# A delta-rule attention block with mixture of experts: the second batch's score product and decay product moved next to the first's, and the load of the inversion lanes moved up

## The chip, the cores and the metric

One Trainium2 chip, one of its cores. The metric is the device time of one launch in microseconds: the median of the timed runs. A profile of one execution stands beside it; its span is the time from the first to the last instruction of that execution.

## What is computed

Input x is 8 sequences of 256 tokens with 256 features. The first layer, cut to what matters:

```
xn = layernorm(x);  q, k, v, z = xn @ W_qkvz            (16 key heads, 32 value heads, 128 wide)
q, k, v = silu(causal depthwise conv, 4 taps);  q, k normalised;  beta = sigmoid(b), g = decay
for each token t:   S = S * exp(g_t);  S += k_t (beta_t (v_t - k_t S))^T;   o_t = q_t S
x = x + (rmsnorm(o) * (1 + norm_w) * silu(z)) @ W_out
```

The second layer adds a mixture of 8 experts (top 1, hidden 352) and a shared expert. The change touches the first layer alone.

## The kernel before, in words

The recurrence over tokens is computed in chunks of 128 tokens, two to a sequence. Within a chunk it becomes matrix products: scores of the keys (and queries) against the keys, multiplied by decays, and the inverse of a 128x128 triangular matrix. That inverse is built from the inverses of its 32x32 diagonal blocks, which GpSimd computes by forward substitution, and from products that join them.

**The stream.** There are 16 passes (one key head with its two value heads each) of 4 items (two batches, that is two sequences, each). `run_stream` calls one `slot(it)` per item, on each engine, with two slots ahead of the first item and two behind the last. A slot works on several items at once: in the names of the code `it` is the item being finished, `before` the item one earlier, and `i1`, `i2`, `i3` are the items one, two and three later. Five functions named `slot`, one per engine, write the order of the work out by hand; each engine does its list strictly in that order, and semaphores tie them together. SyncE (SP) and ScalarE also issue DMAs from their lists.

**TensorE's slot** (L657) begins with `phase0(it, 0)` (L527; its products are at L534). It waits for the diagonal blocks that VectorE has transposed into X. Then come `phase4(before, 1)`, `step1(i2, 0)`, `phase1(it, 0)`, `phase5(before, 1)`, `project_out(before, 0)` (L645), `kq_tile(i3, 0)` (L456, project at L430), `phase2`, `phase6`, `step1(i2, 1)`, `v_tile(i1, 0)`, `phase3`, `phase7`, `kq_tile(i3, 1)` and so on, to `k_sums(i3)`, eight products of one column.

`step1(it, bi)` (L516) computes the scores of one batch into banks 2 and 3 (L522, L524), the same two banks for both batches. It waits for `a_ab` at 2*bi: the second batch's product waits until VectorE has read the first batch's scores. `kq_tile(i3, 1)` waits for `kq_cv`, that is until the convolution taps of the first tile are done; `z_tile(it, 0)` (L497) waits for those of the second.

**VectorE's slot** (L1203): `decayed(it, bi)` (L1077, product at L1089) multiplies one batch's scores by the decays in E, out of banks 2 and 3 into AB, in two instructions. Further functions there: `add_output` (L1162), which frees bank 4 for `phase7(before, 1)`, `taps_kq` (L1101) and `taps_v` (L1108) with the taps at L1094, `scaled_v`, `weights_z` in one slot of four, and near the end `diagonal_blocks(i1)` (L1193): three transposes (L1201) from Y to X, which wait for the Y loads.

**ScalarE's slot** (L931): `norms` (L780) forms the norms of i2's keys and queries; its last instruction (L794) waits for `o_rq`, VectorE's reading of the old value. `decays` (L796) makes the factors E by four exponentials a batch. `gates_in` (L809) issues the load of GB. `tap_kq` (L827) starts each tile's taps, `silu_kq` (L839) needs a function table load, `square_o` (L924) squares outputs. `lanes_in(i2)` (L817) issues the load of AL, the 32x32 blocks laid out for GpSimd; it waits until the stores of those blocks have landed (`l_st`).

**The chain of one item.** `decayed(i2, 1)` is the second half of the item's AB. SP's `blocks_out` (L343) waits for it and stores the diagonal blocks to `a_blocks` in memory, four DMAs. `lanes_in` loads them as AL. GpSimd's `invert` (L1335) does 31 dependent steps (L1350, L1354). SP's `inverses_in` (L356), a slot later, stores the result to `x_blocks`, waits for it (`l_sx`), and loads Y with four DMAs. `diagonal_blocks` transposes, and `phase0` of the slot after that uses it. SP's slot does, after weights, `blocks_out(i2)` and then `inverses_in(i1)`; GpSimd's does `masks(i3)`, `clear_x10(before)`, `invert(i2)`.

Of the kernel before, what the change touches and what calls it, by code (L numbers as in the profile page):

```python
# [80 lines left out]
def wait(eng, signal, of, k):  # L81
    value = signal.value(of, k)
    if not isinstance(value, int) or value > 0:
        eng.wait_ge(signal.sem, value)
# [14 lines left out]
def block_kernel(nc, x, Wkq, Wv, Wz, Wo, cwkq, cwv, Wba, dt_bias, A_log, norm_w, Wg, W1, W3, W2, sw1, sw3, sw2,  # L99
                 out, g_dram, xd_dram, oe_dram, a_dram, x_dram):  # L100
    with ExitStack() as ctx:
# [189 lines left out]
        with nc.Block() as block:  # L291
# [121 lines left out]
            def _(pe):  # L413
# [42 lines left out]
                def kq_tile(it, ct):  # L456
                    if not it.live:
                        return
                    if ct == 0:
                        wait(pe, lo_kq, it.n, 1)  # L460
                        wait(pe, b_ln, it, 0)
                        if it.at(-5).live:
                            wait(pe, o_sum, it.at(-5), 1)
                    else:
                        wait(pe, kq_cv, it, 1)
                    project(bank[0], wkq, 1 - ct, it).then_inc(kq_pe.sem, 1)
# [49 lines left out]
                def step1(it, bi):  # L516
                    if not it.live:
                        return
                    b = 2 * (it.s % 2) + bi
                    wait(pe, kq_si, it, 2)  # L520
                    wait(pe, a_ab, it, 2 * bi)
                    mm(bank[2][:, :], KQ[:, b, 1, 0:P], KQ[:, b, :, :].rearrange("p a t -> p (a t)"),  # L522
                       start=True, stop=True)
                    mm(bank[3][:, 0:S], KQ[:, b, 1, P:S], KQ[:, b, :, P:S], start=True, stop=True)\  # L524
                        .then_inc(a_pe.sem, 1)
# [119 lines left out]
                def project_out(it, bi):  # L645
                    if not it.live:
                        return
                    b = batch(it, bi)
                    wait(pe, wo_sc, it.n, 2)
                    wait(pe, z_mul, it, bi + 1)  # L650
                    for c in range(2):
                        for v in range(2):
                            ins = mm(bank[4][:, c * D:(c + 1) * D], zs[:, v, b * S + c * P:b * S + (c + 1) * P],  # L653
                                     wo[:, v, :], start=(v == 0), stop=(v == 1))
                    ins.then_inc(op_pe.sem, 1)

                def slot(it):  # L657
                    before, i1, i2, i3 = it.at(-1), it.at(1), it.at(2), it.at(3)
                    phase0(it, 0)
                    phase4(before, 1)  # L660
                    step1(i2, 0)

                    phase1(it, 0)
                    phase5(before, 1)
                    project_out(before, 0)
                    kq_tile(i3, 0)

                    phase2(it, 0)
                    phase6(before, 1)
                    step1(i2, 1)  # L670
                    v_tile(i1, 0)

                    phase3(it, 0)
                    phase7(before, 1)
                    kq_tile(i3, 1)

                    phase4(it, 0)
                    phase0(it, 1)
                    v_transpose(i1, 0)
                    v_tile(i1, 1)  # L680

                    phase5(it, 0)
                    z_tile(it, 0)
                    phase1(it, 1)
                    project_out(before, 1)

                    phase6(it, 0)
                    phase2(it, 1)
                    v_transpose(i1, 1)
                    z_and_sums(it, before, i3)  # L690

                    phase7(it, 0)
                    phase3(it, 1)
                    k_sums(i3)
# [27 lines left out]
            def _(act):  # L722
# [57 lines left out]
                def norms(it):  # L780
                    if not it.live:
                        return
                    s4 = slice(4 * it.s, 4 * it.s + 4)
                    wait(act, b_bias, it.at(-4), 1)
                    wait(act, kq_ss, it, 1)
                    a(lns[:, :, s4], bank[0][:, 0:8].rearrange("p (a t) -> p a t", a=2), ACT.Ln, bias=epsb[:, 1:2])\
                        .then_inc(b_ln.sem, 1)
                    wait(act, b_ln, it, 1)
                    wait(act, r_1, it.at(-4), 2)
                    a(nk[:, s4], lns[:, 1, s4], ACT.Exp, scale=0.5).then_inc(b_nk.sem, 1)  # L790
                    wait(act, op_ev, it.at(-4), 4)
                    a(rq[:, s4], lns[:, 0, s4], ACT.Exp, scale=-0.5).then_inc(b_rq.sem, 1)
                    wait(act, o_rq, it.at(-4), 1)
                    a(rq2[:, s4], lns[:, 0, s4], ACT.Exp, scale=-1.0).then_inc(b_rq.sem, 1)  # L794

# [13 lines left out]
                def gates_in(it):  # L809
                    if not it.live:  # L810
                        return
                    wait(act, e_ex, it.at(-2), 8)
                    src = g_dram[2 * it.s:2 * it.s + 2, bass.ds(2 * it.n, 2), :].rearrange("b v t -> b (v t)")
                    act.dma_start(GB[:, it.s % 2, :, :].rearrange("p (b v) t -> p b (v t)", b=2),
                                  src.partition_broadcast(P)).then_inc(g_in[it.s].sem, 16)
# [115 lines left out]
                def slot(it):  # L931
                    before, i1, i2, i3 = it.at(-1), it.at(1), it.at(2), it.at(3)
                    norms(i2)
                    take_d0(before, 1)
                    decays(i2, 0)

                    decays(i2, 1)
                    gates_in(i3)
                    if it.s == 0:
                        weights_z(it.n)  # L940

                    tap_kq(i3, 0)
                    take_y10(it, 0)
                    take_u64(it, 0)
                    take_d1(before, 1)

                    tap_v(i1, 0)
                    take_y3(it, 0)
                    silu_kq(i3, 0)
                    square_o(before, 1)  # L950
                    tap_kq(i3, 1)
                    square_kq(i3, 0)
                    lanes_in(i2)

                    take_d0(it, 0)
                    silu_v(i1, 0)
                    tap_v(i1, 1)

                    silu_kq(i3, 1)
                    square_kq(i3, 1)  # L960
                    silu_z(it, 0)
                    if it.s == 0:
                        weights_kq(it.n + 1)

                    take_d1(it, 0)
                    take_y10(it, 1)
                    take_u64(it, 1)
                    silu_v(i1, 1)
                    silu_z(it, 1)
                    if it.s == 2:  # L970
                        weights_v(it.n + 1)

                    square_o(it, 0)
                    take_y3(it, 1)
                    if i3.live:
                        nc.scalar.preload_act_table_set(EXP_SET)
# [28 lines left out]
            def _(dve):  # L1005
# [197 lines left out]
                def slot(it):  # L1203
                    before, i1, i2, i3 = it.at(-1), it.at(1), it.at(2), it.at(3)
                    bias_j(i2)
                    add_squares(it.at(-2))
                    take_u32(it, 0)
                    add_heads(before, 0)
                    gated(before, 0)

                    take_x10(it, 0)
                    take_r1(before, 1)
                    decayed(i2, 0)
                    add_output(before, 0)

                    taps_kq(i3, 0)
                    scaled_v(it, 0)
                    decayed(i2, 1)
                    if it.s == 0:
                        weights_z(it.n)  # L1220

                    taps_v(i1, 0)

                    taps_kq(i3, 1)
                    take_u32(it, 1)
                    add_heads(before, 1)
                    gated(before, 1)

                    take_r1(it, 0)
                    take_x10(it, 1)  # L1230
                    taps_v(i1, 1)
                    add_output(before, 1)

                    diagonal_blocks(i1)
                    if it.s == 0:
                        weights_kq(it.n + 1)
                    if it.s == 2:
                        weights_v(it.n + 1)

                    scaled_v(it, 1)  # L1240
                    if it.s == 0:
                        weights_o(it.n)
# [555 lines left out]
```

## Time and profile before

| what | us |
|---|---|
| timed runs, median of 3 | 2304.74 |
| lowest and highest of them | 2289.74, 2308.17 |
| the profiled execution, its own time | 2287.83 |
| span of the profiled execution | 2286.1 |
| TensorE busy in the span | 2076.7 |
| VectorE, ScalarE, GpSimd busy | 1489.4, 1249.9, 1317.4 |
| mean granted clock of TensorE in the span, share of full speed | 0.949 |

The profiled execution is 1.7 us longer than its span, and lies at the low end of the timed runs. All times in the rows are from the span's start. The stream of slots lasts from some 50 us to some 2050 us of the span; ahead of it are layer norm and gates, behind it the second layer.

### The profile page before, as it was taken

The numbers are of one execution on the slowest core, as the hardware profiler recorded it, in microseconds if no ns is written. First come the engines' busy times: TensorE is split into PE (matmuls) and PEld (weight loads), VectorE is DVE, ScalarE is ACT, GpSimd is POOL, SyncE is SP. The second block draws the span as 40 slices with busy tenths as digits, with TensorE's granted clock in tenths as the row PEclk, the third lists the DMA queues.
The fourth block names the chain that finished last, engine by engine and source line by source line (L and its number), as shares of the span: only waits on it lengthen the run. The fifth ranks groups of instructions, "written<-read, shape, count | busy, mean of one in ns | idle before, by whom it ended". The sixth has DMA issues, their size and how long they took to land. (4 is left out here: it accounts for less than half of the span.)

```text
span 2286.1 us, 42386 instructions
## 1 busy us (share of the span) xinstructions
PE 2076.7 (91%) x13240; PEld 1522.5 (67%) x13240; DVE 1489.4 (65%) x2867; ACT 1249.9 (55%) x2731; POOL 1317.4 (58%) x4301
## 2 busy tenths in 40 slices
PE   5599999999999999999999999999999999985894
PEld 2367766777667777777677777677676767774473
DVE  5476776667676667777767677776667777644211
ACT  4466665566556556666665666666565566531121
POOL 2566666666666566666666666666566666630202
PEclk8799999999999999999999999999999999996997
DMA  3222222232222222222222222222222222103124
GB/s 102 61 61 52 60 54 56 52 66 51 53 57 52 57 61 58 55 61 57 55 52 64 55 53 56 56 58 56 59 60 53 55 64 52 42 19 113 55 89 135
DMA packets 267710, 138.80 MB, mean 61 GB/s; under 512 B 215168, under 2 KB 233568, under 8 KB 267360
## 3 DMA queue, kind: packets, MB, share of 16 engines
q1 hardware_dynamic: 240368, 65.31, 12.9%
q10 hardware_dynamic: 25584, 66.59, 10.5%
q0 software_dynamic: 1536, 4.20, 0.6%
q8 instruction: 108, 1.77, 0.3%
q14 instruction: 114, 0.93, 0.1%
HBM read 110.62 MB, written 25.43 MB: 60 GB/s over the span
## 5 line engine op out<-in xcount | busy, mean ns | idle before, releaser
L1350 POOL TENSOR_TENSOR tmpL<-AL,XL 128x60 f32<-128x60 f32 (+24 forms) x1984 | 569.4, 287 | 520.9 <-DMA AL<-a_blocks 370.4
L1354 POOL TENSOR_TENSOR XL<-XL,tmpL 128x60 f32<-128x60 f32 (+24 forms) x1984 | 579.4, 292 | 155.3
L1094 DVE SCALAR_TENSOR_TENSOR cbuf<-bank,ckq,cbuf 128x510 f32<-128x510 f32 (+2 forms) x384 | 286.7, 746 | 93.4 <-ACT cbuf L836 83.1
L1201 DVE STREAM_TRANSPOSE X<-Y 32x256 f32<-32x256 f32 x192 | 83.4, 434 | 349.5 <-DMA Y<-x_blocks 345.4
L1094 DVE SCALAR_TENSOR_TENSOR cbuf<-bank,cv,cbuf 128x510 f32<-128x510 f32 (+2 forms) x384 | 286.1, 745 | 14.1 <-ACT cbuf L863 3.0
L653 PE MATMUL bank<-wo,zs 128*128 128x256 f32 x1024 | 249.4, 386 | 2.0 <-DVE zs L1159 1.9
L1089 DVE TENSOR_TENSOR AB<-E,bank 128x1024 f32<-128x1024 f32 (+1 forms) x256 | 231.7, 946 | 8.2 <-ACT E L806 7.0
L653 PEld LDWEIGHTS bank<-wo,zs 128*128 128x128 f32 x1024 | 184.4, 190 | 27.5 <-issue 2.1
L430 PE MATMUL bank<-xnT,wkq 128*128 128x512 f16 x768 | 189.2, 383 | 0.6 <-DVE cbuf L1094 0.6
L430 PE MATMUL bank<-xnT,wv 128*128 128x512 f16 x768 | 186.6, 379 | 0.0
L836 ACT ACTIVATE cbuf<-bank,ckq 128x512 f32<-128x512 f32 x128 | 87.9, 687 | 175.9 <-PE bank L430 174.8
L534 PE MATMUL bank<-AB,X 128*64 128x64 f32 x1024 | 92.6, 238 | 87.9 <-DVE X L1201 87.9
L863 ACT ACTIVATE cbuf<-bank,cv 128x512 f32<-128x512 f32 x128 | 88.0, 687 | 136.4 <-PE bank L430 136.4
L601 PE MATMUL bank<-AB,D 128*128 128x256 f32 x512 | 160.1, 394 | 0.6 <-ACT D L922 0.6
L522 PE MATMUL bank<-KV 128*128 128x512 f32 x256 | 155.1, 692 | 3.0 <-DVE AB L1089 3.0
L880 ACT ACTIVATE zs<-bank 128x512 f32<-128x512 f32 x128 | 76.3, 596 | 126.0 <-PE bank L637 122.6
L534 PEld LDWEIGHTS bank<-AB,X 128*64 128x64 f32 x1024 | 74.2, 145 | 100.2 <-DVE X L1201 92.3
L804 ACT ACTIVATE E<-GB,biasJ 128x256 f32<-128x256 f32 x256 | 127.1, 496 | 17.5 <-DVE biasJ L1074 14.5
L637 PE MATMUL bank<-xnT,wz 128*128 128x512 f16 x384 | 135.4, 380 | 0.0
L922 ACT ACTIVATE D<-bank 128x256 f32<-128x256 f32 x128 | 49.0, 383 | 147.0 <-PE bank L591 145.5
L430 PEld LDWEIGHTS bank<-xnT,wkq 128*128 128x128 f16 x768 | 75.5, 99 | 74.3 <-issue 3.9
L430 PEld LDWEIGHTS bank<-xnT,wv 128*128 128x128 f16 x768 | 75.1, 98 | 70.2
(183 smaller groups left out, 4285.6 us busy)
## 6 DMA issues: line engine op xcount, KB each, us to landing
AL<-a_blocks ACTq DMA_DIRECT2D x64, 512.0 KB
GB<-g_rows ACTq DMA_DIRECT2D x63, 512.0 KB, 4.8
a_blocks<-AB SPq DMA_DIRECT2D x256, 32.0 KB, 1.6
x_blocks<-XL SPq DMA_DIRECT2D x64, 128.0 KB, 6.4
Y<-x_blocks SPq DMA_DIRECT2D x256, 32.0 KB, 2.0
AB<-in_W SPq DMA_DIRECT2D x12, 352.0 KB, 4.0
wst<-in_Wkq SPq DMA_DIRECT2D x16, 256.0 KB, 2.6
wst<-in_Wv SPq DMA_DIRECT2D x16, 256.0 KB, 2.5
```

What stands on the lines that cost most here:

```text
L430: ins = mm(out_, w[:, wh, kc, cols], xnT[:, xh, kc, blk * 512:(blk + 1) * 512], start=(i == 0), stop=(i == len(steps) - 1))
L522: mm(bank[2][:, :], KQ[:, b, 1, 0:P], KQ[:, b, :, :].rearrange("p a t -> p (a t)"), start=True, stop=True)
L534: ins = mm(bank[5][0:64, m * 64:m * 64 + 64], units(X, it, bi)[:, m, 0:64], blocks_of(a_units(it)[:, 4 * bi + m, :], 1), start=True, stop= ...
L601: mm(bank[4][:, v * S:(v + 1) * S], D0[:, bi, v * P:(v + 1) * P], AB[:, 2 * batch(it, bi) + v, 0:S], start=True, stop=False)
L637: ins = mm(bank[1][:, :], w[:, kc, P:2 * P], xnT[:, xh, kc, it.s * 512:(it.s + 1) * 512], start=(i == 0), stop=(i == 5))
L653: ins = mm(bank[4][:, c * D:(c + 1) * D], zs[:, v, b * S + c * P:b * S + (c + 1) * P], wo[:, v, :], start=(v == 0), stop=(v == 1))
L804: a(E[:, bi, v, 0:S], GB[:, it.s % 2, 2 * bi + v, :], ACT.Exp, bias=biasJ[:, v, t:t + 1])\
L863: a(cbuf[:, 1, :, :].rearrange("p b t -> p (b t)"), bank[1][:, :], ACT.Copy, scale=cv[:, vt, 3:4]).then_inc(v_w3.sem, 1)
L1089: v_.tensor_tensor(o, e, kk, ALU.mult).then_inc(a_ab.sem, 1)
L1094: ins = v_.scalar_tensor_tensor(out=c, in0=ps[:, :, 0:S - d], scalar=taps[:, 3 - d:4 - d], in1=c, op0=ALU.mult, op1=ALU.add)
L1350: g_.tensor_tensor(t, a_blk[:, j, j + 1:BLK].unsqueeze(1).to_broadcast([P, k, m]), XL[:, r, 0:k, j].unsqueeze(2).to_broadcast([P, k, m]), ...
L1354: ins = g_.tensor_tensor(o, o, t, ALU.subtract)
```

## The change

Four edits in the hand-written orders, no instruction added or taken away:

- TensorE: `step1(i2, 1)` is issued ahead of `kq_tile(i3, 0)`, not behind `phase6(before, 1)`. `phase0(it, 0)` and `step1(i2, 0)` stay where they are.
- VectorE: `decayed(i2, 1)` follows `decayed(i2, 0)` directly, ahead of `add_output(before, 0)`, `taps_kq(i3, 0)` and `scaled_v(it, 0)`.
- ScalarE: `lanes_in(i2)` follows `silu_kq(i3, 0)` directly, ahead of `square_o(before, 1)`, `tap_kq(i3, 1)` and `square_kq(i3, 0)`.
- ScalarE: the last instruction of `norms` becomes a function of its own, `norm_squares`, called behind `gates_in(i3)`.

```diff
@@ TensorE, slot
                     phase1(it, 0)
                     phase5(before, 1)
                     project_out(before, 0)
+                    step1(i2, 1)
                     kq_tile(i3, 0)
 
                     phase2(it, 0)
                     phase6(before, 1)
-                    step1(i2, 1)
                     v_tile(i1, 0)
@@ ScalarE, norms
                     a(rq[:, s4], lns[:, 0, s4], ACT.Exp, scale=-0.5).then_inc(b_rq.sem, 1)
+
+                def norm_squares(it):
+                    if not it.live:
+                        return
+                    s4 = slice(4 * it.s, 4 * it.s + 4)
                     wait(act, o_rq, it.at(-4), 1)
                     a(rq2[:, s4], lns[:, 0, s4], ACT.Exp, scale=-1.0).then_inc(b_rq.sem, 1)
@@ ScalarE, slot
                     decays(i2, 1)
                     gates_in(i3)
+                    norm_squares(i2)
...
                     silu_kq(i3, 0)
+                    lanes_in(i2)
                     square_o(before, 1)
                     tap_kq(i3, 1)
                     square_kq(i3, 0)
-                    lanes_in(i2)
@@ VectorE, slot
                     decayed(i2, 0)
+                    decayed(i2, 1)
                     add_output(before, 0)
 
                     taps_kq(i3, 0)
                     scaled_v(it, 0)
-                    decayed(i2, 1)
```

## Rows read from the trace of the kernel before

**Rows 1.** Busy time by stretch: start:end and length, then PE, PEld, DVE, ACT, POOL, granted clock, DMA.
```profile
134.65:2013.37 1878.72, 1794.58 (x11929) 1321.33 (x11928) 1332.76 (x2509) 1138.91 (x2507) 1209.39 (x4023) 0.97 0.24 56
1122.18:1154.91 32.73, 30.19 (x196) 22.17 (x197) 22.57 (x44) 18.37 (x40) 20.02 (x67) 0.95 0.21 54
1154.91:1184.58 29.67, 28.88 (x196) 21.17 (x197) 21.52 (x41) 17.91 (x39) 19.38 (x67) 1.00 0.23 58
```
**Rows 2.** Who waited for whom: total us, times, longest.
```profile
DVE X L1201 <- DMA Y<-x_blocks: 345.4, 64, 18.0
...
PE bank L534 <- DVE X L1201: 87.9, 51, 15.0
```
**Rows 3.** Timeline of VectorE: start, us, work, idle before; transposes number 1, 10, 63.
```profile
103.12 1.36 DVE L1201 STREAM_TRANSPOSE X<-Y 32x256 f32<-32x256 f32 x3 [17.96 <-DMA Y<-x_blocks]
...
380.05 1.37 DVE L1201 STREAM_TRANSPOSE X<-Y 32x256 f32<-32x256 f32 x3 [7.26 <-DMA Y<-x_blocks]
...
2011.95 1.37 DVE L1201 STREAM_TRANSPOSE X<-Y 32x256 f32<-32x256 f32 x3 [5.85 <-DMA Y<-x_blocks]
```
**Rows 4.** Timeline of TensorE: start-up, the slot at 1030.12, that at 1122.18, one late.
```profile
56.82 1.10 PE L522 MATMUL bank<-KV 128*128 128x512 f32 x2 [2.04 <-DVE AB L1089]
...
1030.12 0.68 PE L534 MATMUL bank<-AB,X 128*64 128x64 f32 x8
...
1035.74 1.46 PE L430 MATMUL bank<-xnT,wkq 128*128 128x512 f16 x6
...
1038.28 1.02 PE L522 MATMUL bank<-KV 128*128 128x512 f32 x2
...
1042.98 1.46 PE L430 MATMUL bank<-xnT,wkq 128*128 128x512 f16 x6
...
1060.43 0.68 PE L534 MATMUL bank<-AB,X 128*64 128x64 f32 x8 [1.45 <-DVE X L1201]
...
1122.18 0.68 PE L534 MATMUL bank<-AB,X 128*64 128x64 f32 x8 [2.22 <-DVE X L1201]
...
1129.62 1.46 PE L430 MATMUL bank<-xnT,wkq 128*128 128x512 f16 x6
...
1991.30 1.02 PE L522 MATMUL bank<-KV 128*128 128x512 f32 x2
```
**Rows 5.** Timeline of VectorE: start-up, the slot at 1030.12, one late.
```profile
54.85 1.82 DVE L1089 TENSOR_TENSOR AB<-E,bank 128x1024 f32<-128x1024 f32 x2 [4.67 <-ACT E L806]
...
1034.56 1.81 DVE L1089 TENSOR_TENSOR AB<-E,bank 128x1024 f32<-128x1024 f32 x2
1036.28 0.87 DVE L1170 SCALAR_TENSOR_TENSOR xacc<-bank,rq,xacc 128x256 f32<-128x256 f32 x2
1038.03 2.31 DVE L1094 SCALAR_TENSOR_TENSOR cbuf<-bank,ckq,cbuf 128x510 f32<-128x510 f32 x3 [0.88 <-ACT cbuf L836]
...
1040.52 1.81 DVE L1089 TENSOR_TENSOR AB<-E,bank 128x1024 f32<-128x1024 f32 x2
...
1059.01 1.36 DVE L1201 STREAM_TRANSPOSE X<-Y 32x256 f32<-32x256 f32 x3 [5.73 <-DMA Y<-x_blocks]
...
1992.89 1.82 DVE L1089 TENSOR_TENSOR AB<-E,bank 128x1024 f32<-128x1024 f32 x2 [1.04 <-PE bank L524]
```
**Rows 6.** Timeline of ScalarE (ACTq: its DMA issues): an AL load, the slot at 1030.12.
```profile
365.29 0.53 ACTq L825 DMA_DIRECT2D AL<-a_blocks  x1
...
1032.12 0.36 ACTq L814 DMA_DIRECT2D GB<-g_rows  x1
...
1034.48 0.39 ACT L806 ACTIVATE E<-GM,biasJ 128x128 f32<-128x128 f32 x1
...
1043.41 0.63 ACT L845 ACTIVATE KV<-cbuf 128x512 f32<-128x512 f32 x1
...
1045.49 0.53 ACTq L825 DMA_DIRECT2D AL<-a_blocks  x1
```
**Rows 7.** Timeline of SP's DMA issues in the slot at 1030.12.
```profile
1042.42 1.78 SPq L353 DMA_DIRECT2D a_blocks<-AB  x4
```

## The prediction

> **What bounds the kernel now.** I read the busy times and the clock over the whole stream of slots first, then the list of waits, then one slot on each engine. TensorE is busy for 1794.6 of the 1878.7 us from the second slot to the last but one; no other engine passes 1333 [rows 1]. The list of waits shows the one place where it waits: phase 0 (L534), 87.9 us, for VectorE's transposes of Y, which wait for the Y loads themselves, 345 us [rows 2]. So a slot has two bounds of nearly the same length: TensorE's own order, and a chain: decayed blocks, store, AL load (the lanes), 31 steps on GpSimd, store, Y load, three transposes, phase 0 two slots later.
>
> The slot: the transposes start 64 times, and from the first to number 63 there are 62 slots, (2011.95 - 103.12) / 62 = 30.79 us each [rows 3]. The slot from 1030.12 to 1060.43 begins without a wait and ends with one of 1.45 us, so TensorE's own order takes 30.31 - 1.45 = 28.86 us [rows 4]. The mean slot loses 1.93 us, 120 us over 62.
>
> Where do they go? L534 waits 87.9 us, 15.0 of them once at the start [rows 2]: some 70 us. Much of the rest is the clock behind such a wait. The slot at 1122.18 begins behind 2.22 us of waiting and is 7.44 us from phase 0 to its first key/query tile (1129.62); the slot at 1030.12, without a wait, 5.62 us: 1.8 us more [rows 4]. Its granted clock is 0.95, its neighbour's 1.00, though that one too begins behind a wait; and over the stream it is 0.97 [rows 1]. With two levels, 1.2 and 2.4 GHz, 0.97 is 6% of 1879 us at the lower one, which costs some 50 us.
>
> One rule has a say here. The row has TensorE idle for 1878.7 - 1794.6 = 84 us. If this alone were to be had, less 48 us that the change adds below, the result would be 2288 - 36 = 2252 us. The Trainium skill (Perfetto Trace Analysis, Identifying the Most-Contended Engine) says that matmul busy time is a poor measure of how near an engine is to its roofline. The trace bears that out: 30.19 us busy against 28.88 for the same 196 matmuls in two slots [rows 1], the clock being the difference.
>
> **The change part by part.** Times in brackets are from the start of phase 0 in the slot at 1030.12.
>
> *Scores of the second batch ahead of the kq tile.* They write banks 2 and 3, which decayed(i2, 0) is still reading. VectorE ends that at 1034.56 + 1.81 = 1036.37 (6.25), and from such an end to the product that waits for it it is 56.82 - (54.85 + 1.82) = 0.15 us [rows 4, 5]. The scores start at 6.40, while TensorE is free for them at 1035.74 (5.62) [rows 4]. That is a new stall of 0.78 us in every slot. Nothing hides it: TensorE is in order, and all behind it is shifted. 62 x 0.78 = +48 us. Bounds: 0, if the decay were done in time; 0.9, where phase 0 was waited for and the order before it is tighter. I take 0.78, from the slot without a wait, which is what slots are to become.
>
> *decayed(i2, 1) right behind decayed(i2, 0).* From the product's start to its decay's start it is 1992.89 - 1991.30 = 1.59 us [rows 4, 5]. So the decay runs from 6.40 + 1.59 = 8.0 to 9.8; now it ends at 1040.52 + 1.81 (12.2). Behind it on VectorE are add_output (0.87 us, to 10.7) and taps_kq (2.31 us, to 13.0; now 10.2) [rows 5]. For those taps the second kq tile waits; its place is 1042.98 (12.86) [rows 4] + 0.78 = 13.64. So 0.6 us of cover is left, and the cost is nothing; were the cover gone, each 0.1 us would cost 6 us in all. The v taps come some 0.4 us later than with the shift alone, behind which their transposes still have room, but for one slot in four, in which weights_z lies between: 0.2 us, my estimate from these rows, 3 us in all.
>
> *The lanes.* SP issues the stores of a_blocks 0.09 us behind the decay, at 1042.42 [rows 5, 7], and the AL load goes out 3.07 us behind the first of them, at 1045.49 [rows 6]. I read it as this landing that sets it now. After: stores at 9.9, landed at 13.0. lanes_in will stand behind silu_kq(i3, 0), which waits for the taps that end at 13.0 too. ScalarE's sequencer issues DMAs ahead of work still queued for the engine: the GB load stands behind eight exponentials in the program and is issued at 1032.12, while the last of them runs at 1034.48 [rows 6]. So I put the AL load at 13.1, not behind the start of the silu (1043.41, with the shift 14.1, issue at 14.5). In this slot it is at 15.4 now. Bounds: 13.1 and 14.5. The nearer row is that of the other DMA on the same engine, so 13.1.
>
> *What that does to phase 0.* The next transposes belong to the item before, whose x store and Y loads run while this AL load is in flight. From AL load to transposes it is 1059.01 - 1045.49 = 13.5 us, and 380.05 - 365.29 = 14.8 in the longest such case [rows 3, 5, 6]. The transposes take 1.4 us: 13.1 + 13.5 + 1.4 = 28.0, at the longest 29.3, against a slot of 28.86 + 0.78 = 29.64. No wait is left, nor the clock that it lowers, and TensorE's own order is the only bound. What is late next is this order, with 0.3 to 1.6 us to spare. With the load at 14.5 the longest case would wait again, by 1.1 us. GpSimd, busy for 20 us of a slot [rows 1], keeps pace.
>
> *norm_squares later.* The wait for VectorE that it holds no longer stands ahead of take_d0 at the slot's start; but the product behind that (phase 5) has its place behind phases 0, 4, 1 and four scores, and did not wait here [rows 4]. In its new place its input is long there. Nothing either way.
>
> **Sum.** 62 x (30.79 - 29.64) = 71 us saved; less 3 for the slots with weights_z; I add 2, an estimate, for the first AL load and the waits of the last slots. The profiled execution took 2287.8 us, 1.7 us of it around the span: 2287.8 - 70 = 2218 us. The three timed runs are at 2290 to 2308, median 2304.7, so the profiled one was at their low end. I ascribe that scatter to waits and clock, which go, and predict 2220.
>
> **Rivals.** *The new stall lowers the clock.* At 1.8 us a time, as behind phase 0, this costs up to 62 x 1.8 = 112 us: 2330, slower than before; it decides from 39 of the 62 slots on (70 / 1.8). For it: stalls at phase 0 do this. Against: this stall lies between the output projection and the scores, the longest products of the slot, while phase 0 has one-column sums before it and 64-column products behind; and the slot at 1030.12, in which those stand back to back, needs no more than 28.86 us. In a third of the slots: 2257.
>
> *The load goes out behind the silu, or the cover of 0.6 us is gone.* At 14.5 its issue lies on ScalarE between silu and second tap, for whose taps the z product waits with little to spare. Up to 0.4 us a slot is 25, and a wait of 0.1 at phase 0 is 6 more: 2250.
>
> *The load moves, the arrival doesn't.* If x store and Y loads set the transposes by themselves, or GpSimd's rate does, the slot stays at 30.79 and the time at 2288. The mechanism is sharing: the transfers of SP and ScalarE are in flight together, and an earlier AL load only gets in the way of an earlier store. Against it: in both rows the arrival stands 13.5 to 14.8 us behind the AL load [rows 3, 5, 6], and GpSimd has a third of the slot free [rows 1]. The Trainium skill (DMA: Bandwidth & Descriptors, Issuing engines are not separate DMA queues) says that DMAs started by different engines interleave on the same DMA engines. By that rule the arrival follows the AL load, the 13.5 us hold, and the rival gets little; were they independent, phase 0 would have still less to wait for.
>
> **Chances.** Forecast 0.63; load behind the silu or cover gone 0.15; clock low in some slots, still faster, 0.08; low in more than 39, slower, 0.08; no change 0.06. About 1% is what a measurement of this kernel can tell from no change. Faster by over 1%: 0.85 (the first two and most of the third); within 1%: 0.07; slower by more: 0.08. The range goes from 2195, a stall of half its size, to 2275, the second and third case with more of their price.
>
> **What would show it.** Right: the second scores (L522) wait 0.7 to 0.9 us for L1089 in nearly every slot; L534 waits less than 15 us beyond the first; stores of a_blocks near 10 and AL near 13 from phase 0; a granted clock of 0.99 or 1.00 over the stream; transposes 29.6 to 29.8 us apart. Wrong: a low clock behind L522, a wait at the second kq tile or at z, AL near 14.5, or L534 still waiting over 0.5 us a slot.

## The result, and the profile after

| kernel | median us of the runs | lowest and highest | ratio to before, 95% interval |
|---|---|---|---|
| before, in the same session | 2306.45 | 2289.74, 2309.47 (4 runs) | |
| after | 2243.32 | 2241.56, 2248.85 (4 runs) | 0.9755 [0.9723, 0.9786] |

The change makes the kernel 2.4% faster. Forecast were 2220 us (range 2195 to 2275): the time lies inside the range, and 23 us above the forecast. The profiled execution took 2241.56 us, its span is 2239.8.

The whole stream first, by stretch: start:end and length, then busy time of PE, PEld, DVE, ACT, POOL, granted clock, DMA share, GB/s. The first row is the stretch that answers to the first of [rows 1], from the second phase 0 to the 63rd; the second is an undisturbed slot, the third a slot of the slowest kind.

```profile
138.10:1964.63 1826.53, 1768.68 (x11929) 1299.95 (x11929) 1336.08 (x2510) 1135.27 (x2507) 1202.41 (x4021) 1.00 0.25 58
1037.49:1067.06 29.57, 28.89 (x198) 21.32 (x197) 21.21 (x40) 18.27 (x41) 20.29 (x70) 1.00 0.26 59
976.18:1007.80 31.62, 30.49 (x196) 22.01 (x197) 22.82 (x44) 17.57 (x41) 20.40 (x68) 0.95 0.22 55
```

The stretch is 52.2 us shorter (1878.7 to 1826.5). It comes from two places: 25.9 us less TensorE busy time for the same products (1794.6 to 1768.7), with the granted clock up from 0.97 to 1.00 of the 2.4 GHz level, and 26.3 us less idle time (84.1 to 57.8).

The list of waits tells what the idle time is made of now: who waited for whom, total us, times, longest.

```profile
DVE X L1207 <- DMA Y<-x_blocks: 192.8, 64, 8.7
...
PE bank L522 <- DVE AB L1095: 49.4, 64, 4.6
...
PE bank L534 <- DVE X L1207: 18.1, 13, 7.4
```

Against [rows 2]: phase 0 waits 18.1 us where it waited 87.9, and 7.4 of that is the first time. VectorE's transposes wait 193 us for Y where they waited 345. New is L522, the second batch's scores: 49.4 us in 64 waits. So 62 us of waiting at phase 0 (72.9 to 10.7 beyond the first) were traded for 49 at L522, of which 40 lie in the stretch above, and the clock came on top.

Now one undisturbed slot, that at 1037.49, on TensorE (start, us, work, idle before and what ended it):

```profile
1037.49 0.68 PE L534 MATMUL bank<-AB,X 128*64 128x64 f32 x8
...
1043.82 1.10 PE L522 MATMUL bank<-KV 128*128 128x512 f32 x2 [0.68 <-DVE AB L1095]
...
1051.14 1.46 PE L430 MATMUL bank<-xnT,wkq 128*128 128x512 f16 x6
...
1055.87 1.46 PE L430 MATMUL bank<-xnT,wz 128*128 128x512 f16 x6
...
1067.06 0.68 PE L534 MATMUL bank<-AB,X 128*64 128x64 f32 x8
```

on VectorE, in the same slot:

```profile
1041.86 1.81 DVE L1095 TENSOR_TENSOR AB<-E,bank 128x1024 f32<-128x1024 f32 x2
1045.48 1.82 DVE L1095 TENSOR_TENSOR AB<-E,bank 128x1024 f32<-128x1024 f32 x2 [1.81 <-PE bank L524]
...
1048.00 2.30 DVE L1100 SCALAR_TENSOR_TENSOR cbuf<-bank,ckq,cbuf 128x510 f32<-128x510 f32 x3
...
1063.35 1.37 DVE L1207 STREAM_TRANSPOSE X<-Y 32x256 f32<-32x256 f32 x3 [1.92 <-DMA Y<-x_blocks]
```

and on ScalarE (ACTq is a DMA issue of its sequencer), and SP:

```profile
1050.27 1.28 ACT L850 ACT_TABLE_LOAD   x1
1050.47 0.53 ACTq L830 DMA_DIRECT2D AL<-a_blocks  x1
1051.57 0.63 ACT L850 ACTIVATE KV<-cbuf 128x512 f32<-128x512 f32 x1
```

```profile
1047.40 1.78 SPq L353 DMA_DIRECT2D a_blocks<-AB  x4
```

Read from the slot's start: the scores wait 0.68 us and start at 6.33; their decay runs from 7.99 to 9.81; the stores of a_blocks go out at 9.91 and the AL load at 12.98; the taps end at 12.81, 0.84 us ahead of the second kq tile at 13.65; the transposes start at 25.9, and TensorE is back at phase 0 at 29.57 without a wait. That is 28.89 us of products and 0.68 us of stall.

### The profile page after: what moved, and what is told of

Its sections match the earlier page's. It is cut to its first block and busy times, and to the rows that moved or that the text cites. A ratio compares the mean times of both kernels' runs of the same rounds, so it can differ in the third digit from the quotient of the medians.

```text
span 2239.8 us, 42386 instructions
## 1 busy us (share of the span) xinstructions
PE 2051.9 (92%) x13240; PEld 1500.0 (67%) x13240; DVE 1496.2 (67%) x2867; ACT 1246.8 (56%) x2731; POOL 1310.0 (58%) x4301
## 3 DMA queue, kind: packets, MB, share of 16 engines
q1 hardware_dynamic: 240368, 65.31, 13.1%
q8 instruction: 108, 1.77, 0.3%
## 5 line engine op out<-in xcount | busy, mean ns | idle before, releaser
L653 PE MATMUL bank<-wo,zs 128*128 128x256 f32 x1024 | 254.1, 391 | 1.9 <-DVE zs L1165 1.9
L522 PE MATMUL bank<-KV 128*128 128x512 f32 x256 | 142.9, 641 | 49.4 <-DVE AB L1095 49.4
L809 ACT ACTIVATE E<-GB,biasJ 128x256 f32<-128x256 f32 x256 | 127.2, 497 | 10.2 <-DVE biasJ L1080 7.0
L868 ACT ACTIVATE cbuf<-bank,cv 128x512 f32<-128x512 f32 x128 | 87.9, 687 | 72.4 <-PE bank L430 72.4
L1176 DVE SCALAR_TENSOR_TENSOR xacc<-bank,rq,xacc 128x256 f32<-128x256 f32 x256 | 111.2, 476 | 8.9 <-PE bank L653 8.9
L430 PE MATMUL bank<-xnT,wz 128*128 128x512 f16 (+1 forms) x432 | 105.3, 381 | 6.3 <-DVE cbuf L1100 5.0
```

The source lines that it names most:

```text
L430: ins = mm(out_, w[:, wh, kc, cols], xnT[:, xh, kc, blk * 512:(blk + 1) * 512], start=(i == 0), stop=(i == len(steps) - 1))
L809: a(E[:, bi, v, 0:S], GB[:, it.s % 2, 2 * bi + v, :], ACT.Exp, bias=biasJ[:, v, t:t + 1])\
L868: a(cbuf[:, 1, :, :].rearrange("p b t -> p (b t)"), bank[1][:, :], ACT.Copy, scale=cv[:, vt, 3:4]).then_inc(v_w3.sem, 1)
L1176: v_.scalar_tensor_tensor(out=xacc[:, t, :], in0=bank[4][:, c * D:(c + 1) * D], scalar=rq[:, t:t + 1], in1=xacc[:, t, :], op0=ALU.mult, op ...
```

## The experiments

All ratios are against the kernel before on the same chip. A mean slot is the time from the first phase 0 to the 63rd, over 62. "Wait at phase 0" is the list's total less its longest entry, which is the first one of the stream. "AL load" is its mean distance from phase 0.

| kernel | ratio [95%] | mean slot | wait at phase 0 | AL load | clock in the stream |
|---|---|---|---|---|---|
| before | 1 | 30.79 | 72.9 | 16.3 | 0.97 |
| after | 0.9755 [0.9723, 0.9786] | 29.93 | 10.7 | 13.6 | 1.00 |
| e1_lanes_back | 1.0021 [0.9995, 1.0046] | 30.61 | 36.5 | 15.9 | 0.99 |
| e2_lanes_only | 1.0225 [1.0194, 1.0256] | 31.57 | 10.2 | 15.6 | 0.98 |
| e3_norms_back | 0.9777 [0.9741, 0.9813] | 29.87 | 8.1 | 13.6 | 1.00 |
| e4_bank_wait | 0.9606 [0.9571, 0.9640] | 29.29 | 7.1 | 13.0 | 1.00 |
| e5_addout_between | 0.9731 [0.9690, 0.9772] | 29.98 | 10.2 | 13.8 | 1.00 |
| e6_kq_first | 0.9604 [0.9567, 0.9641] | 29.38 | 11.0 | 13.7 | 1.00 |
| e7_bank_wait_addout | 0.9589 [0.9552, 0.9626] | 29.33 | 11.8 | 13.0 | 1.00 |
| e8_all | 0.9845 [0.9809, 0.9882] | 30.49 | 45.9 | 15.5 | 0.98 |

**Each half alone.** The first run leaves the scores and the decay early and puts the load back:

```diff
 (after, ScalarE)
                     silu_kq(i3, 0)
-                    lanes_in(i2)
                     square_o(before, 1)
                     tap_kq(i3, 1)
                     square_kq(i3, 0)
+                    lanes_in(i2)
```

> The changed kernel with lanes_in(i2) back behind square_kq(i3, 0), all else as changed. My theory: the stores land at 13.0 us from phase 0 either way, but the load now goes out behind the second tap, at about 15.2 us instead of 13.1. The transposes follow at 15.2 + 13.5 + 1.4 = 30.1 us, past TensorE's own 29.6, so a wait of about 0.5 us at phase 0 comes back and some low clock behind it: slots of 30.5 us, 2275 to 2285 us in all (about 0.99 of the kernel before). The ScalarE stall ahead of the second tap in the slots with a late landing goes, and the z product waits no longer. Rival: the earlier decay product alone brings the gain and the place of lanes_in is worth nothing: 2242 us.

The second does the opposite: the kernel before, with that one move alone.

```diff
 (before, ScalarE)
                     silu_kq(i3, 0)
+                    lanes_in(i2)
                     square_o(before, 1)
                     tap_kq(i3, 1)
                     square_kq(i3, 0)
-                    lanes_in(i2)
```

> The kernel before with only lanes_in(i2) moved to behind silu_kq(i3, 0). My theory: the landing of the stores (15.2 us from phase 0) sets the load, not its place in ScalarE's order, so it still goes out at 15.2; but ScalarE now stands still for it ahead of square_o and the second tap, which slips from 14.2 to about 16.3, and the z product with it. Slots of 28.9 + 2.0 = 30.9 us or more in place of 30.8: 2290 to 2330 us. Rival: the place in ScalarE's order sets the load, and this alone brings most of the gain: 2240 to 2260 us.

With the load put back the whole gain is gone: 2293.57 us, ratio 1.0021, 9 us above the range that I had given. The stores are early (9.9 from phase 0), but the load now stands in ScalarE's order: in the slot that starts at 1095.62 it goes out at 1111.01, 15.4 in.

```profile
1111.01 0.53 ACTq L830 DMA_DIRECT2D AL<-a_blocks  x1
```

So the stall at L522 is paid (51.6 us in that kernel's list of waits), phase 0 still waits 36.5 us, and the two cancel what is saved.

The load's move alone is a loss of 2.2%: 2336.98 us, 7 us above the range I had given. There ScalarE comes to lanes_in at 13.8 from phase 0 and the stores, issued behind the late decay, land only at 15.3. The timeline of ScalarE in the slot that starts at 1051.20 shows it:

```profile
1064.37 0.63 ACT L845 ACTIVATE KV<-cbuf 128x512 f32<-128x512 f32 x1
1066.45 0.53 ACTq L825 DMA_DIRECT2D AL<-a_blocks  x1
1067.08 0.60 ACT L929 ACTIVATE OQ<-bank 128x512 f32<-128x512 f32 x1 [2.09 <-DMA a_blocks<-AB]
```

ScalarE is idle for 2.09 us with work in hand, because its list stands at a DMA that waits for a landing. Phase 5 and the z product pay for it; from this kernel's list of waits:

```profile
PE bank L582 <- ACT D L915: 62.8, 63, 2.3
PE bank L430 <- DVE cbuf L1094: 57.0, 62, 0.9
...
PE bank L534 <- DVE X L1201: 18.1, 15, 7.9
```

That is 120 us of waits, in nearly every slot, where the kernel before has 5 at these two places, for 63 saved at phase 0. The lesson of the pair: in an undisturbed slot the earlier decay brings the landing forward to 13.0, and only then can the load stand at 13 without holding ScalarE up. Either move alone gains nothing.

**norm_squares back in norms.**

```diff
 (after, ScalarE)
                     a(rq[:, s4], lns[:, 0, s4], ACT.Exp, scale=-0.5).then_inc(b_rq.sem, 1)
+                    wait(act, o_rq, it.at(-4), 1)
+                    a(rq2[:, s4], lns[:, 0, s4], ACT.Exp, scale=-1.0).then_inc(b_rq.sem, 1)
...
                     gates_in(i3)
-                    norm_squares(i2)
```

> The changed kernel with norm_squares(i2) back at the end of norms. My theory: nothing, 2242 us within 4, slots of 29.9 us; take_d0 starts up to 1 us later but phase 5 has room. Rival: the wait for VectorE at the head of ScalarE's list held back the decays and phase 5, and its removal is part of the gain: 2255 us or more.

2234.66 us, ratio 0.9777 [0.9741, 0.9813], mean slot 29.87: the same as after within the intervals. The time is 7 us below the one I had given, and so is the kernel before on this chip (2285.58 against 2306.45). This edit is worth nothing that can be measured.

**The stall at L522.** The two scores of a batch go to banks 2 and 3, and the decay reads them with one instruction each. Let the first product wait for the first alone:

```diff
 (after, TensorE, step1)
-                    wait(pe, a_ab, it, 2 * bi)
+                    wait(pe, a_ab, it, bi)
 (the product into bank 2)
+                    wait(pe, a_ab, it, 2 * bi)
 (the product into bank 3)
```

> The changed kernel, the second scores' first product (bank 2) waiting only for the first of the two decay instructions, their second product (bank 3) for both as now. My theory: the new stall at L522 is paid in full by every slot; bank 2 is free 0.6 us before bank 3, and the first product covers the rest, so the stall falls from 0.7 to about 0.15 us, slots from 29.9 to 29.3 us, 2205 us in all. Rival: the stall is not on the path, since the transposes for phase 0 would be late anyway, and the time stays at 2242 us with more wait at L534.

2197.96 us (2205 expected), ratio 0.9606 [0.9571, 0.9640], clear of the interval of after. In an undisturbed slot the second scores start 5.73 from phase 0, with no wait of over 0.15 us, and the slot takes 28.97 us instead of 29.57. On TensorE:

```profile
956.41 0.68 PE L535 MATMUL bank<-AB,X 128*64 128x64 f32 x8
...
962.14 1.10 PE L522 MATMUL bank<-KV 128*128 128x512 f32 x2
...
985.38 0.68 PE L535 MATMUL bank<-AB,X 128*64 128x64 f32 x8
```

The stall was paid in full, as costed: mean slot 29.93 less 29.29 is 0.64 us, 40 us over 62 slots. The next question was whether it can also be filled with work. The kq tile's products are ready there, and VectorE has an idle stretch of 1.8 us between the decays, into which add_output goes. First that second part alone, which also tests the cover of 0.6 us that the forecast gave the taps:

```diff
 (after, VectorE)
                     decayed(i2, 0)
-                    decayed(i2, 1)
                     add_output(before, 0)
+                    decayed(i2, 1)
```

> The changed kernel with VectorE's order decayed(i2, 0), add_output, decayed(i2, 1): the 0.87 us of add_output fall into the 1.8 us in which VectorE waits for the second scores, so that the taps of the kq tile end 0.9 us earlier. Theory A (the cover of 0.6 us ahead of the second kq tile hid the taps): nothing changes, 2238 to 2246 us, ratio 0.975 to 0.978, slots of 29.9 us. Theory B (the cover was gone in part of the slots, and this is what made the slots 0.3 us longer than forecast): 2222 to 2230, ratio 0.968 to 0.971, z product's waits (L430) near nothing.

2240.51 us, ratio 0.9731 [0.9690, 0.9772], mean slot 29.98: no change. The ratio alone lies between the two theories, but the z product waits as before (5.4 us over the 62 slots, 5.0 in after), against theory B. The taps end only 0.5 us earlier, not 0.9 (12.31 from phase 0 against 12.82, medians over the slots), and the second kq tile starts at 13.65 in both: they were covered. Then with TensorE's order as well:

```diff
 (on top of the last, TensorE)
                     project_out(before, 0)
-                    step1(i2, 1)
                     kq_tile(i3, 0)
+                    step1(i2, 1)
```

> The order of the run before (add_output between the decays) and on TensorE the first kq tile ahead of the second scores instead of behind them: 3 us of product fill what was the stall at L522. Theory A (the stall is paid in full, and the early AL load gives the rest): no wait at L522, decay of the second batch at 8.6 to 10.4 from phase 0, AL load near 13.6, 13.6 + 13.5 + 1.4 = 28.5 against a slot of 29.0: 2192 to 2205 us, ratio 0.958 to 0.964. Theory B (an AL load 0.6 us later than 13.0 costs at phase 0): waits at L534 over 0.3 us a slot, 2215 to 2235.

2208.5 us, ratio 0.9604 [0.9567, 0.9641]; the ratio is as expected, the time 3.5 us above its range. On TensorE, in an undisturbed slot:

```profile
1250.82 0.68 PE L534 MATMUL bank<-AB,X 128*64 128x64 f32 x8
...
1257.60 1.02 PE L522 MATMUL bank<-KV 128*128 128x512 f32 x2
...
1279.67 0.68 PE L534 MATMUL bank<-AB,X 128*64 128x64 f32 x8
```

There is no wait at L522, and the slot takes 28.85 us: the 28.86 that the forecast read from [rows 4] as TensorE's own order. The AL load is at 13.4 here, and phase 0 waits no more than before. So with the landings of this kernel a load 0.4 us later is free, and filling a stall does as much as shortening the wait.

**How late may the load be?** Two more, on the kernel that waits bank by bank. One has the order of VectorE from above; the other also moves lanes_in behind the second tap, so that a late landing no longer stops the tap.

```diff
 (bank by bank, VectorE)
-                    decayed(i2, 1)
                     add_output(before, 0)
+                    decayed(i2, 1)
```

> The kernel in which the second scores wait bank by bank, with add_output between the two decays. There add_output fills no stall of TensorE's, but the second decay starts up to 0.2 us later. Theory A: same as the bank-by-bank kernel alone, 2194 to 2202 us, ratio 0.959 to 0.963, slots of 29.2 to 29.3 us. Theory B (there the taps had become late for the second kq tile, which now starts 0.7 us earlier): 2180 to 2190.

```diff
 (on top of the last, ScalarE)
                     silu_kq(i3, 0)
-                    lanes_in(i2)
                     square_o(before, 1)
                     tap_kq(i3, 1)
+                    lanes_in(i2)
                     square_kq(i3, 0)
```

> The run before, and lanes_in behind tap_kq(i3, 1), ahead of square_kq(i3, 0): ScalarE no longer stands at a store that lands late before it has squared the outputs and begun the second tap. Theory A (the z product's waits, 0.2 to 0.7 us in every fifth slot, come from ScalarE standing there): these waits go, but the AL load goes out at 14.5 to 15 from phase 0, 14.7 + 13.5 + 1.4 = 29.6 against a slot of 29.0, so phase 0 waits 0.4 to 0.6 us again in most slots, with the lower clock behind it: 2215 to 2245 us, ratio 0.968 to 0.981. Theory B (z waits for something else, and the load's place within these 1.5 us is free): 2190 to 2200.

The first gave 2204.75 us, ratio 0.9589 [0.9552, 0.9626], no different from bank by bank alone, and 3 us above the range. The second gave 2268.6 us, ratio 0.9845 [0.9809, 0.9882], 24 us above the range that I had given. In its undisturbed slot the load goes out behind the second tap, at 14.7 from phase 0 (the slot starts at 1084.83):

```profile
1099.43 0.69 ACT L842 ACTIVATE cbuf<-bank,ckq 128x512 f32<-128x512 f32 x1
1099.54 0.53 ACTq L831 DMA_DIRECT2D AL<-a_blocks  x1
```

Its list of waits, the rows of phase 0 and of the z product:

```profile
PE bank L535 <- DVE X L1208: 57.1, 46, 11.2
...
PE bank L430 <- DVE cbuf L1101: 5.8, 4, 3.2
```

and its stream, by stretch:

```profile
138.01:1997.16 1859.15, 1796.12 (x11930) 1314.96 (x11929) 1342.47 (x2510) 1142.55 (x2507) 1214.91 (x4033) 0.98 0.24 57
```

The waits at z are gone (9.9 us in 16 waits in the run before it, 5.8 in 4 here; over the slots 4.2 us in 13 slots against 0.2 in one), so it was ScalarE standing at lanes_in that caused them. But a load 2.4 us later (15.5 against 13.0 in the mean) brings back the wait at phase 0, 46 of the 73 us, and the low clock with it: against the run before, idle time is up by 42 us and TensorE's busy time by 28 (1796.1 against 1768.3). This is the cleanest sight of the chain: 14.7 + 13.5 + 1.4 = 29.6 against a slot of 29.0; the median way from AL load to transposes is 13.54 us in this kernel.

## Why the prediction came out as it did

**What it had right.** The direction and the mechanism. Phase 0's wait went, from 73 to 11 us beyond the first, and the clock with it, 0.97 to 1.00. The single times of an undisturbed slot are as given, within 0.2 us: scores at 6.33 (forecast 6.40), decay 7.99 to 9.81 (8.0 to 9.8), stores at 9.91 (9.9), AL load at 12.98 (13.1), taps to 12.81 (13.0), slot 29.57 (29.64). The new stall was read as 0.78 us; it is 0.61 to 0.78, 0.66 in the mean, in all slots behind the first, and a run that removes it gains 0.64 a slot, 40 us where the forecast had 48. No low clock of after stands behind it alone, so that rival falls: all low-clock slots begin with a wait at phase 0. In an undisturbed slot the AL load goes out while ScalarE's table load still runs, ahead of the silu, so the reason that the second rival gave, ScalarE's queue, falls; its late load came all the same, in 18 of 62 slots, for another reason (below). The Trainium skill (Perfetto Trace Analysis, DVE / Act Engine Instruction) draws the sequencer as handing an instruction on to a wait queue and going on itself; the load at 1050.47 inside the table load of 1050.27 to 1051.55 agrees.

**Where it was off: 23.7 us.** The forecast from the profiled execution was 2217.8 (2287.83 - 70), measured 2241.56: 46 us saved where 70 were forecast. The differences below add up to 23.9; the rest is rounding.

| term | forecast | measured | difference |
|---|---|---|---|
| 62 slots, with the 3 us for weights_z | 1840.7 | 1855.9 | +15.2 |
| start of the span to the first phase 0 | 104.6 | 108.7 | +4.2 |
| behind the 63rd phase 0, to the end of the span | 272.7 | 275.2 | +2.5 |
| "I add 2" for first load and last slots | -2 | not there | +2.0 |

- *The slots.* The undisturbed slot is 0.07 us better than forecast, but the mean is 29.93, 0.36 above it. Those 22.6 us over 62 slots are: three slots of 31.6 to 31.7 us at a clock of 0.95, behind waits of 0.42 to 0.83 us at phase 0 (6.2 us); eleven slots in which the z product waits 0.2 to 0.7 us (5.0); the waits at phase 0 beyond the first (6.4, from the single slots); and 5 us of small ones, among them weights_z. The step that failed is the one that took the landing of the stores, 3.07 us, and with it the load at 13.1, from one slot for all. In 18 of the 62 slots the load goes out 4.1 to 5.0 us behind the first store, at 14.0 to 14.9 from phase 0. The bounds (13.1 to 14.5) were there; that a third of the slots would sit at the far end was not. The trace of before could have warned: there it is 4.1 us or more in 7 of 62 slots. The z waits, the low clock and all but 0.3 us of the waits at phase 0, 17 of the 22.6 us, stand behind such loads.
- *The price of a late load* is two-sided, and only one side was costed. The side that was not: ScalarE's list stands at the load until the stores land, which delays the square and the second tap, and with them the taps and the z product. The rival "load goes out behind the silu" had named exactly this neighbour (taps "with little to spare"), at 0.4 us a slot; it came in 11 slots, not in all.
- *The way from load to transposes* was the second thing taken as too steady. The forecast had 13.5 us, at the longest 14.8. The median in after is 13.3 (13.1 in before), but the longest is 15.7, and a late load alone did not make phase 0 wait. There are ten waits at phase 0 from the second to the 62nd. Nine close a slot with a late load in which this way is 14.3 to 15.7 us long; the tenth follows the first slot, whose load goes out at 14.0. In eight of the other nine late slots it is 12.5 to 13.7 and nothing waits; the ninth is the last slot of the 62, where the stream runs out. What lengthens it is its end, from the issue of the Y loads to the transposes: 4.6 to 5.1 us in the ten, 3.2 to 4.4 in the other 52. The slot at 945.46 shows one, on ScalarE, SP, VectorE and TensorE:

```profile
960.00 0.53 ACTq L830 DMA_DIRECT2D AL<-a_blocks  x1
```

```profile
969.65 1.90 SPq L372 DMA_DIRECT2D Y<-x_blocks  x4
```

```profile
974.75 1.37 DVE L1207 STREAM_TRANSPOSE X<-Y 32x256 f32<-32x256 f32 x3 [4.89 <-DMA Y<-x_blocks]
```

```profile
976.18 0.68 PE L534 MATMUL bank<-AB,X 128*64 128x64 f32 x8 [0.61 <-DVE X L1207]
```

The load is at 14.5, the way takes 14.8, the transposes 1.4: 30.7, the length of this slot. The slot behind it is one of the three at the low clock. The late landings and the long ways go with the same small transfers; the last section shows them.

- *The start.* The profiled execution of after is 4.3 us late before the stream begins: its first scores (L522) are at 53.66, those of before at 49.38. I don't ascribe it to the change: the profiled executions fall into two groups, first scores at 49.4 to 50.6 (before, e3, e6, e7, e8) and at 53.3 to 54.4 (after, e1, e2, e4, e5), and e3, e6, e7 and e8 contain parts of the change's order as well. The rows show where the groups part, in the layer norm. While GpSimd clears X and Y, 3.5 to 3.7 us each, one of VectorE's four normalisations of the second group, 0.4 us of work, does not end. In the late group it is the first of the four, and it ends 0.14 or 0.15 us behind the second clearing; in the early group it is the last, and it ends as close behind the first (3.68 us long in before). In after:

```profile
12.63 7.57 DVE L1024 TENSOR_SCALAR AB<-xacc,GB,rstd 128x256 f32<-128x256 f32 x1
```

```profile
16.53 3.52 POOL L1301 MEMSET Y<- 128x4096 f32 x1
```

This part of the program is the same in all ten kernels, and each was profiled once, so what picks the group stays open. I count these 4 us of the 23.7 as luck.

Here is a slot with a late landing, that at 197.68. On SP and ScalarE:

```profile
207.59 1.79 SPq L353 DMA_DIRECT2D a_blocks<-AB  x4
```

```profile
210.46 1.28 ACT L850 ACT_TABLE_LOAD   x1
211.75 0.63 ACT L850 ACTIVATE KV<-cbuf 128x512 f32<-128x512 f32 x1
212.56 0.53 ACTq L830 DMA_DIRECT2D AL<-a_blocks  x1
213.19 0.60 ACT L934 ACTIVATE OQ<-bank 128x512 f32<-128x512 f32 x1 [0.81 <-POOL XL L1360]
```

and on TensorE, the z product:

```profile
216.86 1.46 PE L430 MATMUL bank<-xnT,wz 128*128 128x512 f16 x6 [0.69 <-DVE cbuf L1100]
```

The load goes out 4.97 us behind the stores' issue, not 3.07, and not during the table load but behind the silu; ScalarE is idle for 0.81 us (the name in the brackets is that of a GpSimd instruction which had ended, where ScalarE stood at the load), and z starts at 19.18 from phase 0, not 18.38.

**No change** was the rival with the least for it and is refuted by the change itself, by e1 and by e8: the arrival at phase 0 follows the AL load, in both directions. Over the ten kernels the mean load stands anywhere from 13.0 to 16.3 us behind phase 0, and the median way from it to the transposes is 12.8 to 13.5.

## What to carry to other kernels

- A chain that waits for a DMA's landing and a list that stands at that DMA are one problem: move the producer and the consumer together or not at all. Here the earlier decay alone gained nothing (ratio 1.0021), the earlier load alone cost 2.2%, and both together gained 2.4%.
- Where a reordering makes a stall by a buffer that is still being read, look at how fine the wait is. Waiting for one of two banks, or putting ready work into the gap, brought another 1.5% here, and each was a change of two lines.
- A chain that fits with 0.3 to 1.6 us to spare in an undisturbed slot must be costed with the late landings of the trace as well: the sum of an undisturbed slot was right to 0.07 us here, and the mean slot 0.36 us longer. Take the spread of a landing over all slots, not its value in one.

## What the runs showed of the hardware

**Transfers of kind "instruction" delay small stores and loads.** I had not expected the cause of the late landings. The DMA view of two 1 us windows, both 2 to 3 us behind the first store of a_blocks. The disturbed slot (209.59 to 210.59):

```profile
q1 hardware_dynamic: 322, 0.04, 24.3%
q8 instruction: 1, 0.02, 6.0%
```

The same for an undisturbed slot (180.02 to 181.02):

```profile
q1 hardware_dynamic: 323, 0.04, 23.8%
```

(Queue, kind: packets, MB, share of the time of 16 engines.) One packet of 16 KB, of queue q8, kind "instruction", takes 6.0% of 16 engines for 1 us, that is one engine for 0.96 us. It starts at 210.47 and ends at 211.43. In the next two windows the stores' queue still moves 9 and 8 packets in the disturbed slot, one behind the other from 211.42 on, and in the undisturbed one its next window has none. These 17 are what one of 16 engines has of one of the four stores (1088 / 4 / 16): they waited for the engine. I take such a packet for a fetch of the program, by the name of its kind.

Over the 62 slots, all 18 with a load 4.1 us or more behind the first store have a q8 packet 1.7 to 2.9 us behind that store; of the other 44, four have one, at 4.3. In before, 7 slots have such a late load, all with a packet at 1.6 to 2.0. No run took these packets away, but e6_kq_first shifts them: there 23 slots have one in the 4.5 us behind the store, none from 1.5 to 3.4, and the load goes out 3.9 to 4.3 us behind the store in the ten with a packet at up to 1.5, and 3.1 to 3.2 in twelve of the thirteen with one at 3.5 or later. The long ways of the Y loads in after go with the same packets: all ten have one 2.3 to 2.9 us behind the issue of the loads, and none of the other 52 has one in that span. The page counts 108 such packets in the span, 1.77 MB. The Trainium skill (DMA: Bandwidth & Descriptors, Issuing engines are not separate DMA queues) says that DMAs interleave on the same 16 DMA engines whoever started them; these windows agree: a packet of q8 and packets of q1 follow each other on one engine.

**What the clock fell behind.** In after, every slot behind the first stalls 0.61 to 0.78 us between output projection and scores, and the granted clock stays at the higher level (1.00); three slots that begin with 0.42, 0.61 and 0.83 us of waiting at phase 0 are at 0.95 and 2.0 to 2.1 us longer, while the seven others with a wait, among them 1.02 and 1.54 us, are not. In the kernel with the load's move alone, which stalls twice within 2.5 us, at phase 5 and at z, six slots without any wait at phase 0 are at 0.95 too. One of them on TensorE:

```profile
281.00 0.71 PE L582 MATMUL bank<-D,AB 128*128 128x128 f32 x4 [0.80 <-ACT D L915]
282.65 1.95 PE L430 MATMUL bank<-xnT,wz 128*128 128x512 f16 x6 [0.94 <-DVE cbuf L1094]
284.53 1.12 PE L543 MATMUL bank<-Y,U32b 128*64 128x64 f32 x8
285.58 2.62 PE L653 MATMUL bank<-wo,zs 128*128 128x256 f32 x8
288.04 0.61 PE L591 MATMUL bank<-R,Y 128*128 128x128 f32 x4
```

The z product takes 1.95 us, not 1.46, the products behind it 1.12 and 2.62, not 0.68 and some 2.0, and from 288 on they are as before. So the rival "the new stall lowers the clock" was no idle one: a pair of stalls of this size has the low clock behind it in six slots, the single one of this change in none. What tells a slot in which it falls from one in which it doesn't stays open.
